# Turning each gated tile earlier in a fused scan loop: two lists, one PSUM bank and the order of GpSimd's work

## The chip, the cores and the metric

The kernel runs on one core of a Trainium2 chip. The metric is the device time of one launch in microseconds (us). The kernel before took 2822.12 us (median of 3 runs, 2821.08 to 2829.93).

## The reference

The program is a state-space layer with a gate and then a modulated attention layer, both added to the residual. Only the first matters here. For 4 sequences of 1024 steps, with 512 model and 1024 inner channels:

```python
xr, gate = jnp.split(x @ W_in.T, 2, axis=-1)
...                                   # convolution, silu, layer norm: xn; Bd, Ad, Cm from xn
def step(h, inputs):
    ad, bd, xt, ct = inputs
    h = jnp.clip(h * ad[:, :, None] + bd[:, :, None] * xt[:, None, :], -10.0, 10.0)
    yt = jnp.einsum('bd,bdh->bh', ct, h)
    return (h, yt)
_, ys = jax.lax.scan(step, h0, ...)
y = ys.transpose(1, 0, 2) + D * xn
return y * jax.nn.silu(gate) @ W_out.T
```

The scan is serial over the 1024 steps. The gate product, the multiplication by `silu(gate)` and the output product are not, and they are done beside the scan.

## The kernel before

`scan_phase` runs 32 loop passes (`LOOPS`) of 32 scan steps. A pass has 16 pairs of steps, `v` = 0 to 15, and takes about 28.4 us. Inside it:

- **VectorE** (`dve_loop`, L940) does nothing but the recurrence: one custom instruction for each step, out of a PSUM bank pair `bx[v % 2]`.
- **TensorE** (`pe_loop`, from L1110 on) takes `v` two at a time. For an even `v`: `products_bx(v)` (L1095, the term `bd * xt` of two steps), possibly a `turn`, two pieces of side work of three 512-column matmuls each, `products_bx(v + 1)`, and the readouts of the two pairs before (`readout`, L1105, 32 small matmuls). `products_bx(v)` waits until VectorE has finished pair `v - 2`, so it can run only one pair ahead.
- The side work comes from the list `ORDER`: 8 `GATE` pieces (the product for the gate of tile `it`, two halves of 512 columns) and 8 `OUT` pieces (the output product of tile `j = it - 2`). A "tile" is the 32 steps of one pass for all 4 sequences, 128 rows.
- `turn(pe, j, g)` (L965) transposes one half of the gated rows `yg` of tile `j` into the PSUM bank `p_turn`, so that `OUT` can use it. The dictionary `TURN` says before which `v` the two halves are turned. Half 0 waits for the semaphore `gated`.
- **ScalarE** (`act_loop`) copies the readouts, takes the two gate halves with Silu (`take_gate`, L1002) and writes them to memory, copies each turned half (`take_turned`, L1015 and L1016) and takes the output product (`take_out`, L1029).
- **GpSimd** (`pool_loop`) makes the weights of the next products (`tables`, L1063 and L1065), adds the scan's output to the residual term (`add_y`, L948), multiplies by the gate (`gate_rows`, L953, which signals `gated`), and computes the low parts of the split operands (`split_low` L1011, `low_turned` L1019).
- **SyncE's queue** (`sp_loop`) starts the loads. In pass `it` its order is: wait until the readouts up to `v = 7` of pass `it - 1` are issued (`read`), load the first half of the pass's scan inputs (`load_moving`, L859, 8 transfers), load `bd` (L852), load the scan's output of tile `it - 2` back as `y` (`load_y`, L930, 4 transfers of 128 KB), and so on. `y` is what `add_y` waits for.

So tile `j`'s chain is: `load_y` in SyncE's queue, then `add_y`, `gate_rows`, `turn` half 0, `take_turned`, `low_turned`, `OUT`. All of this is written out by hand; no scheduler moves it.

Of the kernel before, what the change touches and what calls it, by code (L numbers as in the profile page):

```python
# [8 lines left out]
f32 = mybir.dt.float32  # L9
# [3 lines left out]
ACT = mybir.ActivationFunctionType  # L13

P = 128
# [3 lines left out]
NM, NQ, NK, NH = INNER // P, SEQ // P, MODEL // P, SEQ // 512  # L19
HALF = INNER // 2  # L20
# [4 lines left out]
START = 8  # L25
# [7 lines left out]
class Projections:  # L33
# [56 lines left out]
    def pb(self, n, s, d=f32):  # L90
        return self.stack.enter_context(self.nc.psum_tensor("d_" + n, s, d, side="right"))
# [669 lines left out]
def scan_phase(nc, I, Xp, Xn, Bp, Bx, Pd, Iv, Cm, Y, SG, X1, pj, shared, used_before):  # L761
# [19 lines left out]
    PAIRS = STEPS // 2  # L781
    GATE = [("gate", h, k) for h in range(2) for k in range(NK)]
    OUT = [("out", m) for m in range(NM)]
    ORDER = GATE + OUT
    TURN = {NK: 0, 2 * NK: 1}
    assert len(ORDER) == PAIRS
    BEFORE = PAIRS
    with ExitStack() as ctx:
# [27 lines left out]
        zeros = sb("zeros", [P, HALF], bf16)  # L816
        w_hi = sb("w_hi", [P, NK, INNER], f32r); w_lo = sb("w_lo", [P, NK, INNER], f32r)
        x_tile = sb("x_tile", [P, NK, P], f32); x_hi = sb("x_hi", [P, NK, P], f32r); x_lo = sb("x_lo", [P, NK, P], f32r)
        gate = pb("gate", [128, HALF], f32); gates = (gate[:], p_out[:])
        bx = [pb(f"bx{i}", [128, 2, HALF], f32) for i in range(2)]  # L820
        y_psum = pb("y_psum", [128, 512], f32)
        tile_in = sem("tile_in"); gate_ready = sem("gate_ready"); gate_taken = sem("gate_taken"); sg_out = [sem(f"sg_out{i}") for i in range(2)]
# [126 lines left out]
        def gate_rows(e, engine, j):  # L949
            e.wait_ge(mixed, START + j * 2 + 2)  # L950
            e.wait_ge(sg_back, START + j * 16 + 16)
            e.wait_ge(turned, START + j * 2)
            engine.tensor_tensor(out=yg, in0=xn, in1=sg_in, op=ALU.mult).then_inc(gated, 1)  # L953
# [14 lines left out]
        def piece_of(pe, it, j, piece):  # L968
            if piece[0] == "gate":
                _, half, k = piece  # L970
                if piece == GATE[0]:
                    pe.wait_ge(x_split, START + it + 1)
                if k == 0 and half == 0:
                    pe.wait_ge(gate_taken, START + it * 2)
                if k == 0 and half == 1 and j is not None:
                    pe.wait_ge(out_taken, START + j)
                c = slice(half * HALF, (half + 1) * HALF)
                for part, (x_part, w_part) in enumerate(((x_hi, w_hi), (x_hi, w_lo), (x_lo, w_hi))):
                    mm = nc.tensor.matmul(gates[half], x_part[:, k, :], w_part[:, k, c], start=(k == 0 and part == 0), stop=(k == NK - 1 and part == 2))
                if k == NK - 1:  # L980
                    mm.then_inc(gate_ready, 1)
            elif j is not None:
                _, m = piece
                if m % 4 == 0:
                    pe.wait_ge(low_ready, START + j * 2 + m // 4 + 1)
                if m == 0 and it is not None:
                    pe.wait_ge(gate_taken, START + it * 2 + 2)
                elif m == 0:
                    pe.wait_ge(out_taken, START + j)
                for part, (rows, weights) in enumerate(((yg_hi, w_out_hi), (yg_hi, w_out_lo), (yg_lo, w_out_hi))):  # L990
                    mm = nc.tensor.matmul(p_out[:], rows[:, m, :], weights[:, m, :], start=(m == 0 and part == 0), stop=(m == NM - 1 and part == 2))  # L991
                if m == NM - 1:
                    mm.then_inc(out_ready, 1)
            else:
                _, m = piece
                for part in (w_hi, w_lo, w_hi):
                    nc.tensor.matmul(p_turn[:], part[:, m % NK, 0:P], part[:, m % NK, HALF:2 * HALF], start=True, stop=True)

        def take_gate(act, it, half):
            act.wait_ge(gate_ready, START + it * 2 + half + 1)  # L1000
            act.wait_ge(sg_out[half], START + it * 16)
            nc.scalar.activation(sg[:, half, :], gates[half], ACT.Silu).then_inc(gate_taken, 1)  # L1002
            act.wait_ge(gate_taken, START + it * 2 + half + 1)
            act.dma_start(SG[bass.ds(it, 1)].rearrange("o p c -> (o p) c")[:, half * HALF:(half + 1) * HALF], sg[:, half, :]).then_inc(sg_out[half], 16)
        def split_high(act, it):
# [3 lines left out]
        def split_low(pool, it):  # L1009
            pool.wait_ge(x_high, START + it + 1)  # L1010
            nc.gpsimd.tensor_tensor(out=x_lo[:], in0=x_tile[:], in1=x_hi[:].bitcast(f32), op=ALU.subtract).then_inc(x_split, 1)  # L1011
# [53 lines left out]
            nc.gpsimd.tensor_tensor(out=c_weights[:, i], in0=cc, in1=mask_c[:], op=ALU.mult).then_inc(w_ready[i], 1)  # L1065

        def pool_loop(pool, it, turn=True, out=True, split_out=False):
            split_low(pool, it)
            tables(pool, it, 0)
            if split_out:  # L1070
                for c in range(4):
                    out_low_part(pool, c)
            if turn:
                add_y(pool, nc.gpsimd, it + (-2))
                gate_rows(pool, nc.gpsimd, it + (-2))
            tables(pool, it, 1)
            if out:
                add_x(pool, nc.gpsimd, it + (-3))
            if turn:
                low_turned(pool, it + (-2), 0)  # L1080
            if split_out:
                pool.wait_ge(out_in, START + 32)
            scale_rows(pool, nc.gpsimd, it + (-1))
            if turn:
                low_turned(pool, it + (-2), 1)

        def products_bx(pe, it, v):
            i, k = v // (PAIRS // 2), v % (PAIRS // 2) // 2
# [47 lines left out]
            for part in parts:  # L1136
                e.dma_start(dst[part], y_stage[32 * part:32 * part + 32, i]).then_inc(y_out[i], 16)

        def act_loop(act, it, j, more=True, split_out=False):
            for q in range(STEPS // 4):  # L1140
                i = (4 * q) // T
                if q in (1, 3) and j is not None:
                    take_turned(act, j, q // 2)
                if q == 2:
                    take_gate(act, it, 1)
                if q == 7 and j is not None:
                    take_out(act, j)
                act.wait_ge(read, START + it * PAIRS + (BEFORE + 2 * q + 4))
                if (4 * q) % T == 0:
                    act.wait_ge(y_out[i], START + it * 64)  # L1150
                nc.scalar.copy(y_stage[:, i, q % (T // 4), :], y_psum[:, 0:128]).then_inc(y_free, 1)  # L1151
                if (4 * q + 4) % T == 0:
                    act.wait_ge(y_free, START + it * (STEPS // 4) + (q + 2))
                    send_y(act, it, i, range(4) if more or i == 0 else range(2))

                if q == 0:
                    take_gate(act, it, 0)
                if q == 2 and more:
                    split_high(act, it + 1)
                if split_out and q >= 4:  # L1160
                    out_high_part(act, q - 4)

# [3 lines left out]
        with nc.Block() as block:  # L1166
# [40 lines left out]
            @block.scalar  # L1207
            def _(act):
                act_loop(act, 0, None, split_out=True)
                act_loop(act, 1, None)  # L1210
                with act.Fori(0, TILES - OUT_LAG - 1) as j:
                    act_loop(act, j + OUT_LAG, j)
                act_loop(act, LOOPS - 1, TILES - OUT_LAG - 1, more=False)

        loop.close()
# [779 lines left out]
```

## Time and profile before

| | us |
|---|---|
| median of 3 runs | 2822.12 |
| profiled execution | 2821.08 |
| its span, first to last instruction | 2819.3 |
| VectorE's recurrence, first to last start | 468.2 to 1381.3 |
| stretch of the scan loop looked at | 500 to 1380 |
| granted TensorE clock over the span | 0.969 |

Times in the rows are us from the span's start unless a column says ns. "Idle before" is the time for which the engine of the row sat idle ahead of it, and the arrow names what ended that. PE is TensorE's matmuls, PEld its weight loads, DVE VectorE, ACT ScalarE, POOL GpSimd, SP SyncE; a q behind a name is the engine's queue of instructions that issue transfers. A granted clock of 1.00 is 2.4 GHz, one of 0.50 is 1.2 GHz.

### The profile page before, as it was taken

What the parts mean: (1) busy time and instruction counts of PE and PEld (TensorE: products, weight loads), DVE (VectorE), ACT (ScalarE), POOL (GpSimd) and SP (SyncE); (2) the same over time, 40 slices, a digit from 0 to 9 for tenths busy, and PEclk for the clock granted to TensorE, in tenths of its full rate; (3) what the DMA queues carried; (4) which work ended last, traced back from release to release, by engine and by line L of the source; (5) the groups of instructions that cost most, each with busy time, mean ns of one, the idle gap of its engine ahead of it and who ended that gap; (6) DMA issues with size and microseconds to landing.
All of it is one profiled execution on the core that took longest, in us unless ns stands there. A gap on an engine that the chain in (4) does not pass through costs nothing. (4 is left out here: it accounts for less than half of the span.)

```text
span 2819.3 us, 55594 instructions
## 1 busy us (share of the span) xinstructions
PE 2664.5 (95%) x20490; PEld 1450.9 (51%) x20490; DVE 1997.7 (71%) x2112; ACT 1189.7 (42%) x2039; POOL 1280.1 (45%) x583
## 2 busy tenths in 40 slices
PE   7999965999999999999889999879999999999999
PEld 3444332666666666666577777723333333333337
DVE  2688886999999889899833333276777777777626
ACT  2678772222222222222323213146666666666640
POOL 0000001555555555556622121046667777777763
PEclk9999967999999999999999999979999999999999
DMA  3245576898989888989734443462433443444256
GB/s 109 83 160 192 187 261 163 164 186 167 187 169 186 167 184 171 180 172 183 190 112 154 161 140 124 177 151 68 113 99 87 130 109 93 118 120 106 83 187 224
DMA packets 260356, 424.01 MB, mean 150 GB/s; under 512 B 59440, under 2 KB 127664, under 8 KB 253824
## 3 DMA queue, kind: packets, MB, share of 16 engines
q1 hardware_dynamic: 177920, 332.86, 44.5%
q10 hardware_dynamic: 82304, 89.44, 13.8%
q8 instruction: 77, 1.26, 0.2%
q14 instruction: 55, 0.45, 0.1%
HBM read 260.91 MB, written 163.08 MB: 150 GB/s over the span
## 5 line engine op out<-in xcount | busy, mean ns | idle before, releaser
L940 DVE CUSTOM_DVE_ANT_0 b_h<-b_h,b_bx,b_bounds_all 128x512 f32<-128x512 f32 x1024 | 825.6, 806 | 92.6 <-PE b_bx L1095 42.1
L1655 DVE TENSOR_REDUCE e_half_max<-ef_banks 128x4 f32<-128x2048 f32 x256 | 586.3, 2293 | 233.1 <-PE ef_banks L1608 233.1
L1798 POOL TENSOR_TENSOR e_pair_sum<-e_probs 128x2048 f32<-128x2048 f32 x128 | 585.7, 4576 | 264.7 <-PE ef_banks L1647 215.1
L1767 ACT ACTIVATE e_probs<-ef_banks 128x512 f32<-128x512 f32 x1024 | 555.7, 595 | 309.7 <-PE ef_banks L1622 309.6
L1622 PE MATMUL ef_banks<-e_qs,e_ks 97*128 97x512 f32 x1024 | 382.2, 453 | 3.9 <-DVE e_half_max L1655 3.6
L1151 ACT COPY d_v_rows<-b_y_psum 128x128 f32<-128x128 f32 x256 | 67.9, 265 | 642.6 <-PE b_y_psum L1105 642.6
L1622 PEld LDWEIGHTS ef_banks<-e_qs,e_ks 97*128 97x128 f32 x1024 | 154.7, 188 | 330.9 <-ACT e_probs L1767 312.4
L1063 POOL TENSOR_TENSOR b_b_weights<-b_bd,b_mask_b 128x512 fp32r<-128x512 f32 x64 | 82.2, 1285 | 472.0 <-POOLq L861 464.4
L1095 PE MATMUL b_bx<-b_x_moving,b_b_weights 24*128 24x512 f32 x1024 | 255.6, 495 | 27.4 <-POOL b_c_weights L1065 26.9
L1105 PE MATMUL b_y_psum<-b_h,b_c_weights 128*32 128x128 f32 x8224 | 277.8, 276 | 0.5 <-ACT d_v_rows L1151 0.5
L1632 PE MATMUL ef_banks<-e_probs,e_v 128*32 128x512 f32 x2048 | 273.7, 606 | 0.4 <-ACT e_probs L1767 0.4
L1105 PEld LDWEIGHTS b_y_psum<-b_h,b_c_weights 128*32 128x32 f32 x8224 | 208.9, 109 | 63.3 <-issue 62.6
L1095 PEld LDWEIGHTS b_bx<-b_x_moving,b_b_weights 24*128 24x128 f32 x1024 | 94.7, 182 | 171.1 <-DVE b_h L940 120.1
L547 DVE SCALAR_TENSOR_TENSOR a_acc<-a_padded,a_cols,a_acc 128x1024 f32<-128x1024 f32 x96 | 123.3, 1284 | 73.0 <-ACT a_acc L461 70.8
L1647 PE MATMUL ef_banks<-e_pair_sum,e_lanes 128*32 128x256 f32 (+1 forms) x2016 | 163.2, 396 | 3.3 <-POOL e_pair_sum L1798 2.7
L1608 PE MATMUL ef_banks<-ef_mats 32*128 32x512 f32 x1024 | 134.0, 510 | 20.5 <-DVE e_half_max L1655 15.0
L944 POOL TENSOR_TENSOR shared<-shared 128x1024 f32<-128x1024 f32 x31 | 73.8, 2381 | 174.7 <-DMA shared<-xn_full 174.7
L948 POOL TENSOR_TENSOR shared<-shared,b_y 128x1024 f32<-128x1024 f32 x31 | 74.1, 2389 | 169.6 <-DMA b_y<-scan_out 169.6
L375 PE MATMUL a_p_rows<-a_x_t,a_w_in 128*128 128x512 f32 x256 | 115.9, 608 | 19.2 <-DMA a_w_in<-in_w_in_t_dram 18.9
L198 POOL TENSOR_TENSOR d_xl<-d_x,d_s_row 128x512 f32<-128x512 f32 x31 | 47.4, 1538 | 160.8 <-DMA d_x<-x_full 139.3
L991 PE MATMUL b_p_out<-b_w_out_hi,b_yg_hi 128*128 128x512 f32 x256 | 114.9, 449 | 4.3 <-POOL b_yg_lo L1019 4.3
L375 PE MATMUL a_p_rows<-shared,a_w_in 128*128 128x512 f32 x256 | 116.7, 610 | 0.6 <-ACT a_xn L472 0.6
(233 smaller groups left out, 4081.1 us busy)
## 6 DMA issues: line engine op xcount, KB each, us to landing
b_x_moving<-xn_parts SPq DMA_DIRECT2D x252, 128.0 KB
e_ks<-qk_parts ACTq DMA_DIRECT2D x42, 512.0 KB, 4.8
e_qs<-qk_parts ACTq DMA_DIRECT2D x84, 256.0 KB, 3.4
xn_full<-a_xn SPq DMA_DIRECT2D x32, 512.0 KB, 3.3
xn_parts<-a_hi SPq DMA_DIRECT2D x64, 256.0 KB, 2.5
xn_parts<-a_lo SPq DMA_DIRECT2D x64, 256.0 KB, 2.5
silu_gate<-d_v_rows ACTq DMA_DIRECT2D x64, 256.0 KB, 7.3
shared<-silu_gate SPq DMA_DIRECT2D x32, 512.0 KB, 7.5
```

Of the source, the lines that this page charges most:

```text
L375: mm = nc.tensor.matmul(p_rows[m % 2][:, h * 512:h * 512 + 512], w_in[:, k, m * P:(m + 1) * P], x_t[n % 2][:, k, h * 512:h * 512 + 512], s ...
L547: nc.vector.scalar_tensor_tensor(out=acc[:, m % 2, :], in0=padded[:, m % 2, j:j + SEQ], scalar=w_conv[:, m, j:j + 1], in1=acc[:, m % 2, :] ...
L940: return nc.vector._custom_dve(bass.dve_ops.TENSOR_ADD_SAT, **operands)
L1095: m = nc.tensor.matmul(bx[v % 2][:, r, :], b_weights[e * GROUP:e * GROUP + K, i, k, :], x_moving[e * GROUP:e * GROUP + K, i, k, :], start= ...
L1105: m = nc.tensor.matmul(y_psum[32 * j:32 * j + 32, 0:128], c_weights[:, (u // T) % 2, u % T, :], h[:, u % RING, 128 * j:128 * j + 128], sta ...
L1608: mm = nc.tensor.matmul(to[:, h, :], qm[i][h * HD:(h + 1) * HD, rows], km[i][h * HD:(h + 1) * HD, keys * 512:(keys + 1) * 512], start=True ...
L1622: nc.tensor.matmul(p_exp[h % 2], ks[i][:, h, kt * P:(kt + 1) * P], qs[i][:, half, h, :], start=True, stop=True).then_inc(scores, 1)
L1632: mm = nc.tensor.matmul(p_o[HD * h:HD * (h + 1), :], v[n % RING][:, kt, HD * h:HD * (h + 1)], probs[:, g % 4, h, :], start=(kt == 0), stop ...
L1647: mm = nc.tensor.matmul(p_d[HD * h:HD * (h + 1), cols], lanes[:, lane, :], pair_sum[:, t % 2, h, cols], start=(within == 0), stop=(within ...
L1655: nc.vector.tensor_reduce(out=half_max[:, u // UNITS % 2, :, r // NH, r % NH], in_=(banks[:, u % 2 * GROUP:(u % 2 + 1) * GROUP] if u < FIR ...
L1767: nc.scalar.activation(probs[:, g % 4, h, :], p_exp[h % 2], ACT.Exp).then_inc(exps, 1)
L1798: nc.gpsimd.tensor_tensor(out=pair_sum[:, t % 2], in0=probs[:, (2 * t) % 4], in1=probs[:, (2 * t + 1) % 4], op=ALU.add).then_inc(paired, 1)
```

## The change

The side work is put into another order, and the turns come two double pairs earlier. Half 0 is now turned before `v = 0` and half 1 before `v = 4`. `ORDER` becomes: gate half 0, first four output pieces, gate half 1, last four output pieces. Both gate halves use the one PSUM bank `gate`; `p_out` holds only the output product, so `gate_taken` guards the second half instead of `out_taken`, and the output product waits for `out_taken` alone. In ScalarE's order the copy of half 0 moves to the end of the pass before (`ahead`), half 1's to `q == 1`, and `take_gate` of half 1 together with `split_high` to `q == 4`. GpSimd makes the weights ahead of `split_low`, takes `low_turned` of half 0 right behind `gate_rows`, and that of half 1 ahead of `scale_rows`. SyncE's order is as it was.

```diff
-    ORDER = GATE + OUT
-    TURN = {NK: 0, 2 * NK: 1}
+    ORDER = GATE[:NK] + OUT[:NM // 2] + GATE[NK:] + OUT[NM // 2:]
+    TURN = {0: 0, NK: 1}
...
-        gate = pb("gate", [128, HALF], f32); gates = (gate[:], p_out[:])
+        gate = pb("gate", [128, HALF], f32)
...
-                if k == 0 and half == 0:
-                    pe.wait_ge(gate_taken, START + it * 2)
-                if k == 0 and half == 1 and j is not None:
-                    pe.wait_ge(out_taken, START + j)
+                if k == 0:
+                    pe.wait_ge(gate_taken, START + it * 2 + half)
...
-                if m == 0 and it is not None:
-                    pe.wait_ge(gate_taken, START + it * 2 + 2)
-                elif m == 0:
+                if m == 0:
                     pe.wait_ge(out_taken, START + j)
...
         def pool_loop(pool, it, turn=True, out=True, split_out=False):
+            tables(pool, it, 0)
             split_low(pool, it)
-            tables(pool, it, 0)
...
                 gate_rows(pool, nc.gpsimd, it + (-2))
+                low_turned(pool, it + (-2), 0)
             tables(pool, it, 1)
             if out:
                 add_x(pool, nc.gpsimd, it + (-3))
             if turn:
-                low_turned(pool, it + (-2), 0)
+                low_turned(pool, it + (-2), 1)
             if split_out:
                 pool.wait_ge(out_in, START + 32)
             scale_rows(pool, nc.gpsimd, it + (-1))
-            if turn:
-                low_turned(pool, it + (-2), 1)
...
-        def act_loop(act, it, j, more=True, split_out=False):
+        def act_loop(act, it, j, more=True, split_out=False, ahead=None):
             for q in range(STEPS // 4):
                 i = (4 * q) // T
-                if q in (1, 3) and j is not None:
-                    take_turned(act, j, q // 2)
-                if q == 2:
-                    take_gate(act, it, 1)
+                if q == 1 and j is not None:
+                    take_turned(act, j, 1)
                 if q == 7 and j is not None:
                     take_out(act, j)
+                if q == 7 and ahead is not None:
+                    take_turned(act, ahead, 0)
...
-                if q == 2 and more:
-                    split_high(act, it + 1)
+                if q == 4:
+                    take_gate(act, it, 1)
+                    if more:
+                        split_high(act, it + 1)
```

TensorE's order shows where the first turn of a pass stands. In the kernel before, the start of the second loop's body (`v = 0`) reads as follows; L1095 is `products_bx`, L979 the gate product.

```order
L1199 UNCONDITIONAL_BRANCH [waits b_out_split]
L1199 ISA
L1091 ISA [waits b_x_in0]
L1092 ISA [waits b_w_ready0]
L1095 MATMUL b_bx<-b_x_moving,b_b_weights 128x512 [waits b_h_ready]
L1095 MATMUL b_bx<-b_x_moving,b_b_weights 128x512
L972 REGISTER_ALU
L974 REGISTER_ALU [waits b_x_split]
L979 MATMUL b_gate<-b_w_hi,b_x_hi 128x512 [waits b_gate_taken]
L979 MATMUL b_gate<-b_w_lo,b_x_hi 128x512
```

In the changed kernel (L1090 is `products_bx`, L977 the gate product there) the same place has the turn and its wait.

```order
L1196 UNCONDITIONAL_BRANCH [waits b_out_split]
L1196 ISA
L1086 ISA [waits b_x_in0]
L1087 ISA [waits b_w_ready0]
L1090 MATMUL b_bx<-b_x_moving,b_b_weights 128x512 [waits b_h_ready]
L1090 MATMUL b_bx<-b_x_moving,b_b_weights 128x512
L962 REGISTER_ALU
L963 ISA [waits b_gated]
L965 MATMUL b_p_turn<-d_ident,shared 128x128 [waits b_turned_taken]
L965 MATMUL b_p_turn<-d_ident,shared 128x128 x3
L972 REGISTER_ALU
L974 REGISTER_ALU [waits b_x_split]
```

What moved: the wait for `gated` stood four pairs later, behind `products_bx(4)`, and now stands behind `products_bx(0)`, ahead of the first gate piece and of `products_bx(1)`.

GpSimd's pass before, from the weights of the first half on (L948 `add_y`, L953 `gate_rows`, L1063 and L1065 `tables`, L958 `add_x`, L1019 `low_turned`, L944 `scale_rows`):

```order
L948 TENSOR_TENSOR shared<-shared,b_y 128x1024 [waits b_mixed]
L950 REGISTER_ALU
L951 ISA [waits b_mixed]
L952 REGISTER_ALU [waits b_sg_back]
L953 TENSOR_TENSOR shared<-shared 128x1024 [waits b_turned]
L1059 REGISTER_ALU
L1063 TENSOR_TENSOR b_b_weights<-b_bd,b_mask_b 128x512 [waits b_bd_in1,b_read]
L1065 ISA
L1065 TENSOR_TENSOR b_c_weights<-b_c_all,b_mask_c 128x512
```

And in the changed kernel (L1015 is `low_turned` there, L1059 and L1061 `tables`):

```order
L948 TENSOR_TENSOR shared<-shared,b_y 128x1024 [waits b_mixed]
L950 REGISTER_ALU
L951 ISA [waits b_mixed]
L952 REGISTER_ALU [waits b_sg_back]
L953 TENSOR_TENSOR shared<-shared 128x1024 [waits b_turned]
L1014 ISA
L1015 TENSOR_TENSOR b_yg_lo<-b_yg_t,b_yg_hi 128x512 [waits b_turned_taken]
L1055 REGISTER_ALU
L1059 TENSOR_TENSOR b_b_weights<-b_bd,b_mask_b 128x512 [waits b_bd_in1,b_read]
```

What moved: nothing ahead of `gate_rows` but the order of `tables` and `split_low`; behind it, the low part of half 0 now stands ahead of the second half's weights.

## Rows read from the trace of the kernel before

**Rows 1.** Busy time by engine, scan loop; last columns: granted clock, DMA share, GB/s.

```profile
500.00:1380.00 880.00, 875.50 (x10590) 573.46 (x10582) 795.61 (x988) 195.19 (x489) 510.95 (x336) 1.00 0.89 177
```

**Rows 2.** Who waited for whom, 700 to 1300 us: total, times, longest.

```profile
POOL shared L948 <- DMA b_y<-scan_out: 122.0, 21, 7.5
DVE b_h L940 <- PE b_bx L1095: 25.7, 46, 1.6
PE b_p_turn L965 <- POOL shared L953: 1.9, 2, 1.0
```

**Rows 3.** Timeline of VectorE: start, us, instruction, count, idle before.

```profile
799.69 18.91 DVE L940 CUSTOM_DVE_ANT_0 b_h<-b_h,b_bx,b_bounds_all 128x512 f32<-128x512 f32 x22
819.10 6.88 DVE L940 CUSTOM_DVE_ANT_0 b_h<-b_h,b_bx,b_bounds_all 128x512 f32<-128x512 f32 x8 [0.50 <-PE b_bx L1095]
826.39 20.59 DVE L940 CUSTOM_DVE_ANT_0 b_h<-b_h,b_bx,b_bounds_all 128x512 f32<-128x512 f32 x24 [0.41 <-PE b_bx L1095]
```

**Rows 4.** Timeline of TensorE, v = 0 to 4 of one pass.

```profile
809.16 0.49 PE L1095 MATMUL b_bx<-b_x_moving,b_b_weights 24*128 24x512 f32 x2
809.58 0.50 PE L979 MATMUL b_gate<-b_w_hi,b_x_hi 128*128 128x512 f32 x1
...
814.62 0.50 PE L1095 MATMUL b_bx<-b_x_moving,b_b_weights 24*128 24x512 f32 x2
...
816.48 0.66 PE L965 MATMUL b_p_turn<-d_ident,shared 128*128 128x128 f32 x4
...
818.46 0.50 PE L1095 MATMUL b_bx<-b_x_moving,b_b_weights 24*128 24x512 f32 x2
```

**Rows 5.** Timeline of SyncE's queue, same pass.

```profile
795.24 3.36 SPq L859 DMA_DIRECT2D b_x_moving<-xn_parts  x8
...
799.65 2.89 SPq L930 DMA_DIRECT2D b_y<-scan_out  x4
...
816.35 1.84 SPq L919 DMA_DIRECT2D shared<-xn_full  x4
...
821.23 0.37 SPq L933 DMA_DIRECT2D b_x<-in_x_dram  x1
...
823.64 3.36 SPq L859 DMA_DIRECT2D b_x_moving<-xn_parts  x8
```

**Rows 6.** Timeline of GpSimd, same pass.

```profile
810.49 2.38 POOL L948 TENSOR_TENSOR shared<-shared,b_y 128x1024 f32<-128x1024 f32 x1 [5.83 <-DMA b_y<-scan_out]
813.11 2.40 POOL L953 TENSOR_TENSOR shared<-shared 128x1024 f32<-128x1024 f32 x1 [0.25 <-POOL shared L948]
...
818.97 1.28 POOL L1019 TENSOR_TENSOR b_yg_lo<-b_yg_t,b_yg_hi 128x512 fp32r<-128x512 f32 x1
```

**Rows 7.** The tile b_y: issue to landing of its loads.

```profile
DMA to landing us min/median/max: 2.7/7.0/10.5
```

**Rows 8.** SyncE's queue and GpSimd in a later pass.

```profile
996.73 3.37 SPq L859 DMA_DIRECT2D b_x_moving<-xn_parts  x8
...
1001.15 2.89 SPq L930 DMA_DIRECT2D b_y<-scan_out  x4
...
1008.52 2.38 POOL L948 TENSOR_TENSOR shared<-shared,b_y 128x1024 f32<-128x1024 f32 x1 [3.61 <-DMA b_y<-scan_out]
```

**Rows 9.** ScalarE around the second gate half.

```profile
822.03 0.60 ACT L1002 ACTIVATE d_v_rows<-b_p_out 128x512 f32<-128x512 f32 x1 [1.72 <-PE b_p_out L979]
822.78 0.36 ACTq L1004 DMA_DIRECT2D silu_gate<-d_v_rows  x1
823.49 0.27 ACT L1151 COPY d_v_rows<-b_y_psum 128x128 f32<-128x128 f32 x1 [0.87 <-PE b_y_psum L1105]
```

**Rows 10.** TensorE after a pause in the projections, twice (turn, then products).

```profile
1521.03 0.66 PE L1369 MATMUL d_p_turn<-d_ident,d_xl 128*128 128x128 f32 x4 [2.96 <-DVE d_xl_lo L1459]
...
1522.92 0.40 PE L1382 MATMUL d_p_v<-d_w_v_hi,d_xl_hi 128*128 128x512 f32 x1
...
1621.92 1.11 PE L1369 MATMUL d_p_turn<-d_ident,d_xl 128*128 128x128 f32 x4 [2.96 <-DVE d_xl_lo L1459]
...
1625.27 0.40 PE L1382 MATMUL d_p_v<-d_w_v_hi,d_xl_hi 128*128 128x512 f32 x1
```

**Rows 11.** Busy time and granted clock behind the second of those pauses.

```profile
1621.70:1625.00 3.30, 3.08 (x10) 2.60 (x11) 0.85 (x2) 1.21 (x2) 3.18 (x3) 0.50 0.57 230
```

**Rows 12.** TensorE before and after a longer pause, at the loop's start.

```profile
467.27 0.79 PE L1095 MATMUL b_bx<-b_x_moving,b_b_weights 24*128 24x512 f32 x2 [26.95 <-POOL b_c_weights L1065]
467.99 0.80 PE L979 MATMUL b_gate<-b_w_hi,b_x_hi 128*128 128x512 f32 x1
...
470.85 0.74 PE L1095 MATMUL b_bx<-b_x_moving,b_b_weights 24*128 24x512 f32 x2
```

More of the change, by code:

```diff
@@ L972, in piece_of @@
                     pe.wait_ge(x_split, START + it + 1)
-                if k == 0 and half == 0:
-                    pe.wait_ge(gate_taken, START + it * 2)
-                if k == 0 and half == 1 and j is not None:
-                    pe.wait_ge(out_taken, START + j)
+                if k == 0:
+                    pe.wait_ge(gate_taken, START + it * 2 + half)
                 c = slice(half * HALF, (half + 1) * HALF)
                 for part, (x_part, w_part) in enumerate(((x_hi, w_hi), (x_hi, w_lo), (x_lo, w_hi))):
-                    mm = nc.tensor.matmul(gates[half], x_part[:, k, :], w_part[:, k, c], start=(k == 0 and part == 0), stop=(k == NK - 1 and part == 2))
+                    mm = nc.tensor.matmul(gate[:], x_part[:, k, :], w_part[:, k, c], start=(k == 0 and part == 0), stop=(k == NK - 1 and part == 2))
                 if k == NK - 1:
@@ L996, in piece_of @@
                 for part in (w_hi, w_lo, w_hi):
-                    nc.tensor.matmul(p_turn[:], part[:, m % NK, 0:P], part[:, m % NK, HALF:2 * HALF], start=True, stop=True)
+                    nc.tensor.matmul(p_out[:], part[:, m % NK, 0:P], part[:, m % NK, HALF:2 * HALF], start=True, stop=True)
         def take_gate(act, it, half):
@@ L1001, in take_gate @@
             act.wait_ge(sg_out[half], START + it * 16)
-            nc.scalar.activation(sg[:, half, :], gates[half], ACT.Silu).then_inc(gate_taken, 1)
+            nc.scalar.activation(sg[:, half, :], gate[:], ACT.Silu).then_inc(gate_taken, 1)
             act.wait_ge(gate_taken, START + it * 2 + half + 1)
@@ L1209, in _ @@
                 act_loop(act, 0, None, split_out=True)
-                act_loop(act, 1, None)
+                act_loop(act, 1, None, ahead=0)
                 with act.Fori(0, TILES - OUT_LAG - 1) as j:
-                    act_loop(act, j + OUT_LAG, j)
+                    act_loop(act, j + OUT_LAG, j, ahead=j + 1)
                 act_loop(act, LOOPS - 1, TILES - OUT_LAG - 1, more=False)
```

## The prediction, made before the changed kernel was run

> **What bounds the kernel now.** I read the busy times of the scan loop first. VectorE works 795.61 of 880 us, TensorE 875.50, at a granted clock of 1.00, which is 2.4 GHz [rows 1]. Both look full, so the list of waits has to say who leads. VectorE waited for TensorE's products 46 times in 600 us, 25.7 us in all [rows 2]. Its timeline shows the pattern: long unbroken runs of the recurrence, 22 instructions in 18.91 us, which is 0.86 us for each step, and only two short pauses in a pass, 0.50 and 0.41 us [rows 3]. So the serial recurrence sets the time, 32 x 0.86 = 27.5 us of the 28.4 us of a pass, and TensorE touches the path in two places only. The timeline of TensorE shows which: a double pair that begins with `products_bx(v + 1)` at 814.62 ends at 818.46, 3.84 us, because a turn stands in it; four steps of VectorE take 3.44 us [rows 4]. The excess of 0.4 us is the pause. There is a turn in two double pairs of each pass.
>
> The second thing to read is the chain that feeds the turn, since the change moves the turn and leaves the feed. In one pass SyncE's queue starts the scan inputs at 795.24, and then `y` from 799.65 to 802.54 [rows 5]. GpSimd sits idle for 5.83 us until `y` has landed, at 810.49, and finishes `gate_rows` at 813.11 + 2.40 = 815.51 [rows 6]. The turn of half 0 starts at 816.48 [rows 4]. So it starts 0.97 us after its input is ready, and the place where the change puts it is 809.58, right behind `products_bx(0)`. That is 5.93 us too early.
>
> **The change part by part.**
>
> *The turn of half 0 at v = 0.* Count from the start of the scan inputs' loads at 795.24, which waits for TensorE's readouts in the pass before and is not changed. The place of the turn comes 14.34 us after it (809.58). `gated` comes when `y` has landed, plus 2.38 + 0.25 + 2.40, about 5.0 us on GpSimd (815.51 - 810.49). With `y` landing as in this pass, 15.25 us after 795.24, `gated` comes at 20.27 and TensorE waits 5.93 us. Behind the waiting turn stand the gate piece, `products_bx(1)` and the readouts; VectorE needs `products_bx(1)` for its next pair but one and has nothing else to do, so nothing hides the wait. It comes back in each of the 30 passes that have a tile to turn, since the start of `y`'s loads is tied to TensorE's progress in the pass before: a delay of TensorE is handed on to the next load.
>
> Does `y` land as late when the loop is longer? The queue's transfers share the engines that move data, busy 0.89 of the time [rows 1]. Before 823.64, where the next pass's inputs start, `xn` was issued at 816.35 and `x` at 821.23 [rows 5], and ScalarE's write of the second gate half at 822.78 [rows 9]. After the change `xn` starts right behind `gated` and the inputs' loads some 14 us behind it, not 8; the write of the gate half comes behind `y`'s issue, not ahead of it. So less is in flight when the inputs and `y` are asked for. The trace has one pass in which `y` came early: from 996.73 to 1008.52, 11.79 us [rows 8]. That would make `gated` come at 16.8 and the wait 2.5 us. The bounds: the quickest landing of any `y` load is 2.7 us after its issue [rows 7]; the issue ends 7.30 us after 795.24, so `y` lands at 10.0 at the earliest, `gated` comes at 15.0 and the wait is 0.7 us. The upper bound is the present landing, 5.9 us; single loads take up to 3.5 us more than the median (10.5 against 7.0 [rows 7]), but the mean of 30 hardly does. I take 2.9 us, near the early pass, plus some 0.4 us because that write now lies beside `y`'s transfer. Adding 0.1 us for the release makes 3.0.
>
> *The clock behind the wait.* TensorE now stands still for about 3 us in each pass. Two pauses of 2.96 us in the projections show both outcomes. After the first, turn and six products took 1522.92 - 1521.03 = 1.89 us; after the second the same work took 1625.27 - 1621.92 = 3.35 us [rows 10], at a granted clock of 0.50, which is 1.2 GHz [rows 11]. After 26.95 us of idleness the six products at the loop's start took 2.86 us (467.99 to 470.85) [rows 12]. What stands behind the waiting turn is the same amount of work ahead of `products_bx(1)`, so a drop costs 1.5 us, at most 3 if a second double pair runs slowly too, and nothing without a drop. I take two drops in three passes, 1.0 us. The Trainium skill, "TensorE: Matmul & The Clock Gate", in "What's actually happening", puts the cost of warming up below 1% of a typical kernel's span, which here would cap it at 28 us. The 3.35 us against 1.89 speak against the use of that figure for a pause that returns in every pass; with 30 passes my term is 30 us, so the two happen to lie close, and without the term the forecast would be 30 us lower.
>
> *The turn's own time.* There are still two turns in a pass, each in a double pair with six products; the 0.4 us pause at half 1 stays, at v = 4, and that of half 0 is paid behind the wait as it was before. Zero.
>
> *Half 1 and the output pieces.* `OUT` 0 needs the low part of half 0. From the turn at 816.48 to the end of that low part, 818.97 + 1.28, it is 3.8 us [rows 4, 6], and `v = 4` comes two double pairs later, 2 x 3.44 = 6.9 us. `OUT` 4 at `v = 12` has four double pairs, 13.8 us, behind the turn at `v = 4`. Both are covered. In the kernel before, late `gated` or late low parts cost the waits beyond the regular 0.5 us: 25.7 - 42 x 0.5 = 4.7 us in 600 us [rows 2], some 6 us over the loop; they are gone, -6 us. This also takes away the 1.9 us of TensorE's waits for L953 [rows 2].
>
> *The banks.* Gate half 1 in `gate` must wait for Silu of half 0, whose products end two double pairs (6.9 us) before; the output product in `p_out` needs only last pass's copy. Zero, and I see no way below zero, since neither bank was waited for.
>
> *GpSimd's and ScalarE's order.* Weights of a pass are needed long after they are made; GpSimd idles for 5.83 us before `add_y` [rows 6]. ScalarE waits for the turn with nothing of GpSimd's `gated` chain behind it. `split_high` at `q == 4` follows the double pair `v = 10`, two behind the readouts that the inputs' loads wait for, so the next `x_hi` comes some 6.9 + 1.3 us behind these loads' start (a Silu and a cast of about 0.6 us each, as the one in [rows 9]), and `split_low`, 1.3 us more, ends at 9.5, before `y` lands at 11.8. Covered; if it weren't, `add_y` behind it would be late by at most its 1.3 us.
>
> The sum: 30 x (3.0 + 1.0) - 6 = 114 us. The profiled execution took 2821.08 us (median 2822.12, 0.04% more), so 2935 us.
>
> **The rivals.**
>
> *A, y lands no earlier.* The transfer engines could remain as full around `y`. For it: the 15.25 us are the rule in this trace, 122.0 us of idleness in 21 waits, 5.8 us each [rows 2]. Against it: the longer pass moves the same bytes. Wait 5.9 + 0.1, clock 1.5 in every pass since the pause is twice as long: 30 x 7.5 - 6 = +219, 3040 us.
>
> *B, y lands as quickly as it ever did.* Wait 0.7 + 0.1 us, no drop of the clock behind so short a pause: 30 x 0.8 - 6 = +18, 2839 us. For it: 2.7 us were seen [rows 7]. Against: the 8 transfers of inputs still stand ahead of `y` in the queue.
>
> *C, no wait at all.* If `y` landed within 2.0 us of the end of its issue, `gated` would come at 7.3 + 2.0 + 5.0 = 14.3, just when the turn asks for it at 14.34. Then only the -6 us are left and the time is 2815 us, not slower. The deciding point is that landing. The nearest row, a minimum of 2.7 and a median of 7.0 us [rows 7], denies it. The Trainium skill, "DMA: Bandwidth & Descriptors", in "Anatomy of one DMA", gives a fixed part of about 2.0 us for one transfer, by which this case would come about on an empty queue; the trace doesn't agree for this one, with its 7.0.
>
> *D, a second stretch at the low clock.* As the forecast, with wait 3.0 and clock 3.0: 30 x 6.0 - 6 = +174, 2995 us.
>
> **How the numbers follow.** Forecast 0.55 (2885 to 2975 us: wait 1.9 to 3.7, clock 0.5 to 1.5), A 0.15, B 0.11, C 0.04, D 0.15. The range 2865 to 3030 us leaves out B, C and the upper part of A. Slower by over 0.3% (8.5 us, about what a measurement of this kernel can tell from no change) is everything but C and a sliver of B: 0.94. Same: 0.04. Faster: 0.02.
>
> **What would show it.** In the changed profile: PE waits for L953 at the turn ahead of `v = 0` in all 30 passes, 2 to 4 us each; VectorE has one long pause in a pass (3 to 5 us) and one of 0.4 us; a pass takes 32 to 33 us; the granted clock in the loop falls below 1.00; the products behind the turn take 0.63 us in most passes; `y` lands 11 to 13 us after the inputs' loads start. The prediction is wrong if the wait for L953 is absent, if it is above 5 us, or if the clock stays at 1.00.

## The result, and the profile of the changed kernel

The changed kernel took 2974.65 us (median of 4 runs, 2968.91 to 2977.22) against 2825.38 us for the kernel before. The ratio is 1.0525, with a 95% interval of 1.05 to 1.0551, so about 149 us slower. The forecast was 2935 us, with a range of 2865 to 3030.

All of it lies in the scan loop. VectorE's recurrence ran from 468.2 to 1381.3 us before and runs from 467.2 to 1534.5 us now, 1067.3 us against 913.1 us: +154.2 us, of the 154.8 us by which the spans of the two profiled executions differ (2974.1 and 2819.3).

The recurrence on the page of the kernel before, and two groups on the page of the changed kernel (busy us, mean ns; then the idle time before them and what ended most of it):

```profile
L940 DVE CUSTOM_DVE_ANT_0 b_h<-b_h,b_bx,b_bounds_all 128x512 f32<-128x512 f32 x1024 | 825.6, 806 | 92.6 <-PE b_bx L1095 42.1
```

```profile
L940 DVE CUSTOM_DVE_ANT_0 b_h<-b_h,b_bx,b_bounds_all 128x512 f32<-128x512 f32 x1024 | 825.5, 806 | 246.9 <-PE b_bx L1090 199.6
L965 PE MATMUL b_p_turn<-d_ident,shared 128*128 128x128 f32 x256 | 53.5, 345 | 96.9 <-POOL shared L953 92.6
```

VectorE's own work is the same, 825.6 and 825.5 us. What grew is its idle time, by 154.3 us, and it is TensorE's products that end it. TensorE in turn stands still for 92.6 us until `gate_rows` (L953) is done, a wait that was 1.9 us in 600 us before [rows 2].

The list of waits of the changed kernel, 500 to 1500 us (in total, times, longest):

```profile
PE b_p_turn L965 <- POOL shared L953: 89.3, 29, 3.7
POOL shared L948 <- DMA b_y<-scan_out: 52.8, 30, 2.4
```

So the wait comes once in a pass, 3.1 us each. GpSimd still waits for `y`, but 1.8 us in a pass and not 5.8 [rows 2]: mostly `y` comes sooner than it did, and a little GpSimd is later ready for it. One pass in the timeline, SyncE's queue, GpSimd and TensorE's `products_bx(0)` (the rows that answer to [rows 5, 6]):

```profile
848.31 3.36 SPq L859 DMA_DIRECT2D b_x_moving<-xn_parts  x8
...
852.72 2.89 SPq L930 DMA_DIRECT2D b_y<-scan_out  x4
...
859.99 2.38 POOL L948 TENSOR_TENSOR shared<-shared,b_y 128x1024 f32<-128x1024 f32 x1 [1.46 <-DMA b_y<-scan_out]
...
861.84 0.50 PE L1090 MATMUL b_bx<-b_x_moving,b_b_weights 24*128 24x512 f32 x2
...
862.62 2.35 POOL L953 TENSOR_TENSOR shared<-shared 128x1024 f32<-128x1024 f32 x1 [0.25 <-POOL shared L948]
```

`y` lands 11.68 us after the inputs' loads start, against 15.25 before, and `gated` comes at 864.97, 16.66 us after them. Over all passes `y` lands 11.1 to 12.6 us after them, 12.0 in the mean. And TensorE a pass earlier (the rows that answer to [rows 4]):

```profile
827.59 0.50 PE L1090 MATMUL b_bx<-b_x_moving,b_b_weights 24*128 24x512 f32 x2
831.30 1.11 PE L965 MATMUL b_p_turn<-d_ident,shared 128*128 128x128 f32 x4 [3.21 <-POOL shared L953]
832.06 0.78 PE L977 MATMUL b_gate<-b_w_hi,b_x_hi 128*128 128x512 f32 x1
832.64 0.63 PE L977 MATMUL b_gate<-b_w_lo,b_x_hi 128*128 128x512 f32 x1
...
834.90 0.79 PE L1090 MATMUL b_bx<-b_x_moving,b_b_weights 24*128 24x512 f32 x2
835.62 1.75 PE L1100 MATMUL b_y_psum<-b_h,b_c_weights 128*32 128x128 f32 x32
837.30 0.50 PE L1090 MATMUL b_bx<-b_x_moving,b_b_weights 24*128 24x512 f32 x2
```

After the pause the products take 0.63 us, not 0.39, and from the turn to `products_bx(1)` it is 3.60 us, not the 1.98 of before (816.48 to 818.46 [rows 4]). The readouts behind it are slow too: 1.68 us to the next `products_bx` and not 1.01, as in the kernel before:

```profile
822.35 1.08 PE L1105 MATMUL b_y_psum<-b_h,b_c_weights 128*32 128x128 f32 x32
823.36 0.49 PE L1095 MATMUL b_bx<-b_x_moving,b_b_weights 24*128 24x512 f32 x2
```

The granted clock says the same (busy time by engine, then granted clock, DMA share, GB/s):

```profile
831.30:835.00 3.70, 3.70 (x12) 2.66 (x12) 0.00 (x0) 1.07 (x2) 1.27 (x1) 0.50 0.91 124
500.00:1500.00 1000.00, 910.74 (x10269) 597.25 (x10268) 770.31 (x956) 189.05 (x474) 495.97 (x327) 0.92 0.73 151
```

0.50 is 1.2 GHz. Over the loop the mean is 0.92 and was 1.00 [rows 1]: 16% of the loop's time, 160 us of 1000, is spent at the low level, though TensorE stands still for 90 us only. The clock fell in 29 of the 30 passes that turn a tile. VectorE's timeline shows the sum of it in a pass:

```profile
835.83 1.65 DVE L940 CUSTOM_DVE_ANT_0 b_h<-b_h,b_bx,b_bounds_all 128x512 f32<-128x512 f32 x2 [5.72 <-PE b_bx L1090]
837.94 1.65 DVE L940 CUSTOM_DVE_ANT_0 b_h<-b_h,b_bx,b_bounds_all 128x512 f32<-128x512 f32 x2 [0.46 <-PE b_bx L1090]
839.95 3.34 DVE L940 CUSTOM_DVE_ANT_0 b_h<-b_h,b_bx,b_bounds_all 128x512 f32<-128x512 f32 x4 [0.36 <-PE b_bx L1090]
843.78 20.58 DVE L940 CUSTOM_DVE_ANT_0 b_h<-b_h,b_bx,b_bounds_all 128x512 f32<-128x512 f32 x24 [0.49 <-PE b_bx L1090]
```

One long pause of 5.72 us, two short ones behind it, which weren't there before, and the 0.49 us of half 1's turn.

### The profile page after: what moved, and what is told of

It reads as the page before. It is cut to its first block and busy times, and to the rows that moved or that the text cites. A ratio compares the mean times of both kernels' runs of the same rounds, so it can differ in the third digit from the quotient of the medians.

```text
span 2974.1 us, 55595 instructions
## 1 busy us (share of the span) xinstructions
PE 2729.0 (92%) x20489; PEld 1494.2 (50%) x20490; DVE 2002.7 (67%) x2112; ACT 1189.4 (40%) x2039; POOL 1281.9 (43%) x583
## 3 DMA queue, kind: packets, MB, share of 16 engines
q10 hardware_dynamic: 82304, 89.44, 12.1%
## 5 line engine op out<-in xcount | busy, mean ns | idle before, releaser
L940 DVE CUSTOM_DVE_ANT_0 b_h<-b_h,b_bx,b_bounds_all 128x512 f32<-128x512 f32 x1024 | 825.5, 806 | 246.9 <-PE b_bx L1090 199.6
L1059 POOL TENSOR_TENSOR b_b_weights<-b_bd,b_mask_b 128x512 fp32r<-128x512 f32 x64 | 82.3, 1286 | 676.2 <-POOLq L861 463.4
L1100 PE MATMUL b_y_psum<-b_h,b_c_weights 128*32 128x128 f32 x8224 | 292.2, 285 | 0.5 <-ACT d_v_rows L1146 0.5
L1090 PE MATMUL b_bx<-b_x_moving,b_b_weights 24*128 24x512 f32 x1024 | 262.9, 510 | 26.9 <-POOL b_c_weights L1061 26.9
L1100 PEld LDWEIGHTS b_y_psum<-b_h,b_c_weights 128*32 128x32 f32 x8224 | 220.6, 114 | 70.2 <-issue 67.3
L1090 PEld LDWEIGHTS b_bx<-b_x_moving,b_b_weights 24*128 24x128 f32 x1024 | 97.2, 186 | 179.2 <-DVE b_h L940 106.1
L1015 POOL TENSOR_TENSOR b_yg_lo<-b_yg_t,b_yg_hi 128x512 fp32r<-128x512 f32 x64 | 82.1, 1284 | 161.9 <-ACT b_yg_hi L1012 161.9
L965 PE MATMUL b_p_turn<-d_ident,shared 128*128 128x128 f32 x256 | 53.5, 345 | 96.9 <-POOL shared L953 92.6
L977 PE MATMUL b_gate<-b_w_hi,b_x_hi 128*128 128x512 f32 x256 | 128.5, 502 | 0.0
```

The lines of the kernel that those rows point to most:

```text
L940: return nc.vector._custom_dve(bass.dve_ops.TENSOR_ADD_SAT, **operands)
L977: mm = nc.tensor.matmul(gate[:], x_part[:, k, :], w_part[:, k, c], start=(k == 0 and part == 0), stop=(k == NK - 1 and part == 2))
L1090: m = nc.tensor.matmul(bx[v % 2][:, r, :], b_weights[e * GROUP:e * GROUP + K, i, k, :], x_moving[e * GROUP:e * GROUP + K, i, k, :], start= ...
L1100: m = nc.tensor.matmul(y_psum[32 * j:32 * j + 32, 0:128], c_weights[:, (u // T) % 2, u % T, :], h[:, u % RING, 128 * j:128 * j + 128], sta ...
```

## The experiments

**The turn's place alone.** The kernel before, with one number changed:

```diff
-    TURN = {NK: 0, 2 * NK: 1}
+    TURN = {0: 0, 2 * NK: 1}
```

> The kernel before with one entry of TURN changed: half 0 is turned before v = 0 and not before v = 4; the lists, the banks, ScalarE's and GpSimd's orders stay. Theory T (the turn asks for gated before y's load can have led to it; the loss is this wait and the low clock behind it): nearly the whole loss is here, 2955 to 2990 us; the wait for gate_rows stands in each of 30 passes, about 3 us. Rival R1 (the reordering on GpSimd and ScalarE makes gated or the low parts late): 2815 to 2830 us. Rival R2 (the interleaved list and the shared gate bank cost the time): 2815 to 2830 us as well.

Measured: 2958.54 us, ratio 1.0448 (1.0425 to 1.0472). The loop takes 1053.8 us, +140.7 of the changed kernel's +154.2. From 700 to 1300 us:

```profile
PE b_p_turn L965 <- POOL shared L953: 49.2, 18, 3.4
```

The rivals R1 and R2 fall for nine tenths of the loss: lists, bank, and the orders of ScalarE and GpSimd are as before here. The wait is 2.7 us each, somewhat under the changed kernel's. One reason can be read off the order: here the turn of half 1 is at `v = 8`, between the readouts that release `y`'s load and `v = 0`, and its 0.4 us bring `v = 0` later. In the changed kernel it is at `v = 4`, ahead of those readouts. (They are the readouts up to `v = 5`, not 7 as said above, since the first pass counts two readouts more. The two lines of the kernel before show it: these readouts end at 822.35 + 1.08 = 823.43, and the inputs' loads start at 823.64 [rows 5].)

**GpSimd's order alone.** The kernel before with this order on GpSimd:

```diff
+            tables(pool, it, 0)
             split_low(pool, it)
-            tables(pool, it, 0)
...
                 gate_rows(pool, nc.gpsimd, it + (-2))
+                low_turned(pool, it + (-2), 0)
             tables(pool, it, 1)
...
-                low_turned(pool, it + (-2), 0)
+                low_turned(pool, it + (-2), 1)
...
             scale_rows(pool, nc.gpsimd, it + (-1))
-            if turn:
-                low_turned(pool, it + (-2), 1)
```

> The kernel before with the changed kernel's order on GpSimd alone (weights ahead of split_low, the low part of half 0 right behind gate_rows, that of half 1 ahead of scale_rows). T: no change beyond noise, 2812 to 2835 us; the low part of half 0 holds up the second weights by some 4 us, which are needed only at v = 8. R1: slower by tens of us, towards 2975 us.

Measured: 2827.21 us, ratio 1.0 (0.999 to 1.0009). R1 falls for GpSimd's part of the change; ScalarE's order was not run by itself. SyncE's queue and GpSimd in one pass:

```profile
797.03 3.35 SPq L859 DMA_DIRECT2D b_x_moving<-xn_parts  x8
...
809.99 2.38 POOL L948 TENSOR_TENSOR shared<-shared,b_y 128x1024 f32<-128x1024 f32 x1 [7.09 <-DMA b_y<-scan_out]
```

Here `y` lands 12.96 us after the inputs' loads start, 12.6 in the mean against 15.2 in the kernel before, in passes that are no longer. But these loads themselves start 3.3 us later in the pass, and in the pass `y` lands 0.6 us later than before (both counted from VectorE's first step of the pass). Starting the loads later hardly moved the landing, so what is counted from their start is not a fixed time.

**The wait filled with work.** The changed kernel, with products that nobody needs ahead of the wait:

```diff
+                if v == 0 and j is not None:
+                    pe.wait_ge(turned_taken, START + j * 4)
+                    for n in range(12):
+                        nc.tensor.matmul(p_turn[:], w_hi[:, n % NK, 0:P], w_hi[:, n % NK, HALF:2 * HALF], start=True, stop=True)
                 if v in TURN and j is not None:
                     turn(pe, j, TURN[v])
```

> The changed kernel with 12 extra 512-column matmuls (2.7 us at 2.4 GHz, results overwritten) between products_bx(0) and the wait for gated, in each pass that turns a tile. T with its clock term: the wait for gated is the same on the clock on the wall, but TensorE is busy through it, the granted clock stays at 1.00 and the 1.9 us of slow work in each pass go, 2900 to 2925 us. Rival (the clock costs nothing, the rest of the loss is in waits for data): 2970 us or more, since the extra work can only be in the way.

Measured: 2914.49 us, ratio 1.0311 (1.0293 to 1.0328), 60 us faster than the changed kernel, though it does 12 more matmuls in each pass that turns a tile. The loop is 1003.3 us, +90.2 over the kernel before. The window of the loop, and the timeline of TensorE and VectorE:

```profile
500.00:1440.00 940.00, 933.80 (x10620) 619.17 (x10620) 771.10 (x957) 189.98 (x475) 500.62 (x327) 1.00 0.77 161
```

```profile
808.05 3.03 PE L1111 MATMUL b_p_turn<-b_w_hi 128*128 128x512 f32 x12
810.92 0.60 PE L965 MATMUL b_p_turn<-d_ident,shared 128*128 128x128 f32 x4
...
813.47 6.79 DVE L940 CUSTOM_DVE_ANT_0 b_h<-b_h,b_bx,b_bounds_all 128x512 f32<-128x512 f32 x8 [3.31 <-PE b_bx L1090]
820.77 20.59 DVE L940 CUSTOM_DVE_ANT_0 b_h<-b_h,b_bx,b_bounds_all 128x512 f32<-128x512 f32 x24 [0.51 <-PE b_bx L1090]
```

The granted clock (third number from the end of the window) is 1.00 throughout, the long pause is 3.31 us and the two short ones behind it are gone. The added work ends before `gated` comes in most passes, and `gated` comes as late as in the changed kernel, in the mean 17.0 us after the inputs' loads in both. So the run splits the loss: 90.2 us are the wait for `gated`, and 154.2 - 90.2 = 64.0 us, 2.1 us in each of 30 passes, the low clock behind it. The rival falls.

**y loaded first.** The changed kernel, SyncE's order:

```diff
             sp.wait_ge(read, START + it * PAIRS + 8)
-            load_moving(sp, it, 0)
             sp.wait_ge(w_ready[1], START + it * 2 + (-1))
             load_bd(sp, it, 1)
             if y:
                 load_y(sp, it + (-2))
+            load_moving(sp, it, 0)
```

> The changed kernel with one thing moved: in SyncE's queue bd and y are loaded ahead of the 8 transfers of the scan's inputs, not behind them. T: y lands some 6 us after the queue's wait and not 12, gated comes at about 11 us, ahead of the turn at 14.3, no wait, the clock stays at 1.00, 2812 to 2830 us. R1: gated is late from GpSimd's order, not from y, so most of the loss stays, over 2930 us. R2: over 2930 us.

Measured: 2868.08 us, ratio 1.014 (1.0119 to 1.016). 107 of the 149 us are gone, but 41 us over the kernel before are left, where at most 3 were expected. The waits from 700 to 1300 us, and the timeline of ScalarE and GpSimd in one pass:

```profile
POOL b_x_lo L1007 <- ACT b_x_hi L1004: 64.2, 20, 3.2
...
PE b_p_turn L965 <- POOL shared L953: 17.4, 19, 1.3
```

```profile
855.11 0.62 ACT L1004 CAST b_x_hi<-b_x_tile 128x512 fp32r<-128x512 f32 x1 [0.71 <-ACT d_v_rows L998]
...
855.81 1.27 POOL L1007 TENSOR_TENSOR b_x_lo<-b_x_tile,b_x_hi 128x512 fp32r<-128x512 f32 x1 [3.20 <-ACT b_x_hi L1004]
857.04 2.40 POOL L948 TENSOR_TENSOR shared<-shared,b_y 128x1024 f32<-128x1024 f32 x1
```

`add_y` no longer waits for `y` but stands behind `split_low`, and that waits for `x_hi`, which ScalarE gives at `q == 4`. `gated` is still 0.9 us late (17.4 us in 19 waits), and the granted clock over the loop is 0.99. So there are two bounds on the turn: `y`'s load, and close below it `split_high`'s new place.

**Both ahead of the turn.** The run before this one, and `split_low` behind `gate_rows` on GpSimd (in pass 1, which has no tile to turn, it stays where it was):

```diff
-            split_low(pool, it)
...
             if turn:
                 add_y(pool, nc.gpsimd, it + (-2))
                 gate_rows(pool, nc.gpsimd, it + (-2))
+            if not split_out:
+                split_low(pool, it)
```

> The changed kernel with y loaded first, and in GpSimd's order split_low behind gate_rows and not ahead of add_y. In the run y first GpSimd idled 3.2 us a pass for ScalarE's x_hi, which split_high at q == 4 gives late, and gated came 0.9 us behind the turn's place. If this is the second bound on the turn: the wait is gone, 2812 to 2830 us. Rival (the 41 us left there come from the inputs' later landing or from ScalarE's order elsewhere): 2855 us or more.

Measured: 2839.33 us, ratio 1.0056 (1.0037 to 1.0075). The wait for L953 is absent from the list from 700 to 1300 us and the clock is 1.00 from 500 to 1380. 29 of the 41 us were this second bound. What is left, 14 us, stands beside a wait that is new:

```profile
PE b_bx L1093 <- DMA b_x_moving<-xn_parts: 8.4, 10, 1.8
```

The inputs, now behind `y` in the queue, land late in some passes. In the whole loop these waits make 10.5 us, so they can be most of the rest, the first of the two causes that the rival names; no run takes them away to show it.

**The control.** The kernel before with the same order on SyncE's queue.

> The kernel before with bd and y loaded ahead of the scan's inputs, as a control for the run with that order in the changed kernel. T: the turn at v = 4 already had its input, so only the occasional waits go, -6 us, or 0.1 us a pass comes if the inputs land late: 2812 to 2832 us. Rival (loading y ahead of the inputs is itself what leaves the 41 us of the run y first, since the inputs land late): 2850 us or more.

Measured: 2824.81 us, ratio 1.0003 (0.9994 to 1.0013). With the turn at `v = 4`, `y`'s earlier landing is worth nothing and costs nothing.

**The turn one double pair later.** The changed kernel:

```diff
-    TURN = {0: 0, NK: 1}
+    TURN = {2: 0, NK: 1}
```

> The changed kernel with half 0 turned before v = 2 and not v = 0, one double pair (3.44 us) later; all else as changed. T: gated came 3.2 us too late at v = 0 (mean of the trace of after), so at v = 2 the wait is gone or a few tenths in some passes, the clock stays at 1.00; the low part of half 0 is then ready 3.8 us behind the turn, against 3.8 us to the output piece at v = 4, so perhaps 0.3 us there: 2820 to 2845 us. Rival R2 (the list and the bank cost the time wherever the turn stands): 2950 us or more.

Measured: 2891.65 us, ratio 1.0235 (1.0217 to 1.0253), above what was expected and below R2's 2950. The timelines of SyncE's queue, GpSimd and TensorE show two passes in turn:

```profile
817.78 3.35 SPq L859 DMA_DIRECT2D b_x_moving<-xn_parts  x8
830.14 2.38 POOL L948 TENSOR_TENSOR shared<-shared,b_y 128x1024 f32<-128x1024 f32 x1 [2.12 <-DMA b_y<-scan_out]
835.28 0.65 PE L965 MATMUL b_p_turn<-d_ident,shared 128*128 128x128 f32 x4
...
846.27 3.36 SPq L859 DMA_DIRECT2D b_x_moving<-xn_parts  x8
861.85 2.37 POOL L948 TENSOR_TENSOR shared<-shared,b_y 128x1024 f32<-128x1024 f32 x1 [5.37 <-DMA b_y<-scan_out]
866.95 0.65 PE L965 MATMUL b_p_turn<-d_ident,shared 128*128 128x128 f32 x4 [3.22 <-POOL shared L953]
```

In the first `y` lands after 12.36 us and the turn doesn't wait. This makes the pass short, and in the next one `y` lands after 15.58 us, the turn waits, the clock falls and the pass is long, which makes the one behind it quick again. In the passes from the fourth to the tenth the lengths alternate between about 28.5 and 32.7 to 34.8 us. It goes on to the end of the loop: from the fourth pass on `y` lands 11.5 to 12.4 us after the inputs' loads where the pass before took 32.7 us or more, and 15.1 to 17.4 us where it took 28.2 to 28.6. My expectation took one landing for both. R2 falls here too: the short passes, with the list and the bank of the changed kernel, are as short as before.

**The turn behind the products.** The two pauses of 0.4 us in the kernel before:

```diff
-                if v in TURN and j is not None:
-                    turn(pe, j, TURN[v])
                 piece_of(pe, it, j, ORDER[v])
                 piece_of(pe, it, j, ORDER[v + 1])
                 products_bx(pe, it, v + 1)
+                if v in TURN and j is not None:
+                    turn(pe, j, TURN[v])
```

> The kernel before with each turn placed behind products_bx(v + 1) and not ahead of the side work. The reading of the two pauses in a pass (the turn's 0.4 us make products_bx(v + 1) late, the only thing that VectorE waits for): the pauses go, 0.44 us twice in 30 passes, 2795 to 2803 us. Rival (TensorE's total work in these double pairs is the limit, wherever the turn stands): 2820 to 2830 us.

Measured: 2834.56 us, ratio 1.0033 (1.0021 to 1.0044), 9.5 us slower where 22 to 30 us less were expected. My reading of the pauses falls. VectorE's timeline:

```profile
822.67 1.65 DVE L940 CUSTOM_DVE_ANT_0 b_h<-b_h,b_bx,b_bounds_all 128x512 f32<-128x512 f32 x2 [0.38 <-PE b_bx L1095]
824.69 5.11 DVE L940 CUSTOM_DVE_ANT_0 b_h<-b_h,b_bx,b_bounds_all 128x512 f32<-128x512 f32 x6 [0.36 <-PE b_bx L1095]
```

Each turn now makes two pauses of nearly 0.4 us: what TensorE does later there, it hands on to the next products.

**Two matmuls more, two fewer**, in a double pair without a turn (`v = 12`) of the kernel before:

```diff
+                if v == 12 and j is not None:
+                    pe.wait_ge(turned_taken, START + j * 4 + 4)
+                    for n in range(2):
+                        nc.tensor.matmul(p_turn[:], w_hi[:, n % NK, 0:P], w_hi[:, n % NK, HALF:2 * HALF], start=True, stop=True)
```

> The kernel before with two more 512-column matmuls (0.46 us, results overwritten) in one double pair that has no turn, v = 12, in 30 passes. What is tested is the first claim of the prediction, that VectorE's recurrence sets the time and TensorE has slack in such a double pair. If TensorE's short waits for VectorE there (0.36 and 0.20 us) are slack: no change, 2820 to 2830 us. Rival (they are the release of a wait that was due anyway, and TensorE is as full as VectorE): 30 x 0.46 = +14 us, 2836 to 2842 us.

Measured: 2835.57 us, ratio 1.0036 (1.0022 to 1.0049).

The other run leaves out a share of the output product, so its result is not the whole one:

```diff
                 for part, (rows, weights) in enumerate(((yg_hi, w_out_hi), (yg_hi, w_out_lo), (yg_lo, w_out_hi))):
+                    if it is not None and m in (4, 5) and part == 1:
+                        continue
```

> The kernel before with two of the six products of the same double pair (v = 12) left out: the share of the low part of W_out in two of eight blocks of the output product is not computed. If VectorE's recurrence is a bound of its own there: no change, 2820 to 2830 us. Rival (TensorE alone sets the time of every double pair): 30 x 0.46 = -14 us, 2808 to 2816 us.

Measured: 2816.12 us, ratio 0.9961 (0.9947 to 0.9974). So +9 us and -10 us for 0.46 us of TensorE's work more or less in a pass, of 14 that a full TensorE would make. In this double pair TensorE has little slack, though it seems to wait for VectorE. VectorE's pauses at that place, first in the run with two more, then in the one with two fewer:

```profile
808.00 13.71 DVE L940 CUSTOM_DVE_ANT_0 b_h<-b_h,b_bx,b_bounds_all 128x512 f32<-128x512 f32 x16 [0.57 <-PE b_bx L1095]
```

```profile
802.98 20.28 DVE L940 CUSTOM_DVE_ANT_0 b_h<-b_h,b_bx,b_bounds_all 128x512 f32<-128x512 f32 x24 [0.51 <-PE b_bx L1097]
823.62 6.89 DVE L940 CUSTOM_DVE_ANT_0 b_h<-b_h,b_bx,b_bounds_all 128x512 f32<-128x512 f32 x8 [0.36 <-PE b_bx L1097]
```

With more work a third pause stands in the pass. With less, 24 steps take 20.28 us, 0.845 each and not the 0.86 of before [rows 3]: VectorE can go faster than its even pace in the kernel before, so that pace was TensorE's. The 0.845 us are nearly all that it can give (0.806 us of work in a step and some 0.04 between two), which is why not all of the 14 us came.

No run that does the whole computation beats the kernel before.

## Why the prediction was right, and where it was off

**The direction and the mechanism** held. The turn asks for `gated` before it can be there, TensorE stands still, and VectorE behind it. One number in `TURN` brings 141 of the 154 us.

**The landing of `y`.** Taken was some 12.2 us after the inputs' loads (11.8 and 0.4 for the gate half's write); measured were 11.68 in the pass shown and 12.0 in the mean. That a longer pass makes the landing quicker was argued from the transfers in flight and one pass [rows 8]. The run of `TURN` alone, with passes of some 33 us and GpSimd's old order, has the early landing (12.1 in the mean), and within the run with the turn at `v = 2` it follows the length of the pass before. GpSimd's new order alone shortens the count as well, to 12.6, but only because the loads start later there; in the changed kernel they start as early as before, some 14.4 us ahead of VectorE's first step and not 14.9. Rival A, which kept 15.25 us, is out, and so is B. The figure named beside rival C, the fixed part of about 2.0 us of the Trainium skill ("DMA: Bandwidth & Descriptors", "Anatomy of one DMA"), stands there for transfers issued through GpSimd. Those of `y` are issued by SyncE, and their quickest took 2.7 us in the changed kernel too.

**The place of the turn** was off by 0.4 us: 14.34 us behind the inputs' loads was read from the kernel before, where a turn at `v = 8` stands between. With both turns earlier that one is gone from the stretch. From the pass shown, 861.84 (`products_bx(0)`) + 0.42 - 848.31 = 13.95.

**The wait** was forecast at 3.0 us, 90 us in all; the profile has 92.6 us, and the loop with the filled wait is 90.2 us longer than before. The landing came 0.2 us sooner than taken in the mean and the turn's place 0.4 us sooner. The two errors went against each other, so that the wait came out this close is in part luck.

**The clock** is the step that failed in size. Forecast were 1.0 us in a pass, as 1.5 us in two passes of three; it is 2.1 us. Both factors were too small. The granted clock fell in 29 of the 30 passes with a turn. And 1.5 us were counted from the turn to `products_bx(1)` alone, where the changed kernel shows 3.60 - 1.98 = 1.6 us; the readouts behind it cost up to 0.7 us more. VectorE shows the same two parts: against the run with the filled wait its long pause is 1.7 us longer in the mean (5.35 and 3.69), and the two short ones make the other 0.5 of the 2.1. The 64 us of this term, against the forecast 30, make 34 of the 40 us by which the forecast was too low. Two of the signs named ahead missed with it: the long pause was to be 3 to 5 us and a pass 32 to 33, and a pass took 33.7 us in the mean. The Trainium skill's figure that was weighed ("TensorE: Matmul & The Clock Gate", "What's actually happening", a ramp penalty below 1% of a typical kernel's span) would have been 28 us; 64 us are 2.2% of the span of 2974.1 us, so here the trace disagrees: the clock fell in 29 passes. Rival D, with 3.0 us of wait and 3.0 us of clock, 2995 us, lay 20 us above the time and the forecast 40 us below it, so D was the nearer of the two.

**The gain of 6 us** for late waits that would go makes the other 6 of the 40. No run shows it. In the kernel before, TensorE's waits for L953 are 1.9 us in the whole loop, and the control with `y` loaded first, where they are gone, takes the same time.

**GpSimd's and ScalarE's order** was called covered, with `split_low` ending at 9.5 us behind the inputs' loads. In the changed kernel it ends at 10.2 us, so it is covered by a margin of 1.5 us only (GpSimd idles 1.46 us for `y` ahead of L948 in the pass shown); with `y` early it became the bound. That it stood so close wasn't said.

**What bounds the kernel** was put wrongly. The prediction said that the recurrence sets the time and that TensorE touches the path in two places. The last three runs show TensorE as all but full in the double pairs that they touch, `v` = 4, 8 and 12, with VectorE, whose own pace would be 0.843 against 0.86 us a step, only 2% behind; the equal 3.44 us of both engines hid which of them led. It did not harm the sum, since a wait of TensorE stops VectorE either way, but it led to the expectation of the turn behind the products, which was wrong by 35 us (2834.56 against 2795 to 2803).

**The turns, the bank, the output pieces** at zero: no run took the interleaved list, the shared bank or ScalarE's order by itself. The short passes with the turn at `v = 2` and the 13.5 us between the run of `TURN` alone and the changed kernel bound them together with the 0.4 us of the place.

## What to carry to other kernels

Before a consumer is moved ahead in a loop, read when its input is ready, and what starts that input: here the turn had 0.97 us of margin and was moved by 6.9 us, while the load stayed tied to the loop's own progress. A transfer's time to landing is not a constant to be carried over: here it fell when the loop was stretched, rose again behind a short pass, and with GpSimd's order alone changed it fell only because the loads started later. When two engines keep the same pace, take a little work from one and give a little to find out which one leads, rather than believe the short waits in the profile.

## What the runs showed of the hardware

TensorE stood still for some 3.1 us in a pass and then worked at 1.2 GHz for longer than it had paused: 16% of the loop's time was at the low level against 9% of waiting, and of the 171 us at the low level in the loop TensorE was at work for 143. Giving it 12 useless matmuls in the pause kept 2.4 GHz throughout and made the kernel 60 us faster. The loads of `y` took a median of 4.9 us from issue to landing in the changed kernel, against 7.0 before [rows 7], with the transfer engines busy 0.73 of the time and not 0.89; the whole kernel moved the same bytes. Such a median alone doesn't show an earlier landing: with GpSimd's order alone it was 5.0 us too, at a share of 0.84, and `y` landed no earlier in the pass.
